# Moving the transpositions of cross-attention from the even steps to the odd steps

## What was changed

Each of the eight transpositions is issued in an odd step, between that step's products and the weighted sum. Their order and the waits before them are changed to match, and ScalarE's copies and VectorE's normalisations, additions and norm statistics move to the steps that fit the new places. Number and size of the instructions on TensorE stay the same.

```diff
             def one_transpose(u, q, s, first, last):
 
                 more = not (last and q > 1)
-                if s == 0 and not (first and q == 0) and not (last and q == 3):
-                    pe.wait_ge(opsT_ready, TILES * (u + 1) + 4)
+                start, end = first and q == 0, last and q == 3
+                if s == 1 and not start and not end:
+                    pe.wait_ge(avn_ready, 2 * u - 1)
                     transpose_operands(u + 1, (q + 1) % 4, 4)
-                if s == 2 and not (first and q == 0):
-                    if last and q == 3:
+                if s == 3 and more:
+                    pe.wait_ge(opsT_ready, TILES * (u + 2))
+                    if start:
+                        pe.wait_ge(mT_ready, 1)
+                    transpose_operands(u + 2, (q + 2) % 4, 0)
+                if s == 5 and more:
+                    pe.wait_ge(opsT_ready, TILES * (u + 2) + 1)
+                    transpose_operands(u + 2, (q + 2) % 4, 1)
+                if s == 7 and not start:
+                    if more:
+                        pe.wait_ge(opsT_ready, TILES * (u + 2) + 2)
+                    elif not end:
+                        pe.wait_ge(opsT_ready, TILES * (u + 2))
+                    else:
                         pe.wait_ge(avn_ready, 2 * u - 1)
+                    transpose_weighted(u - 1, 1)
+                if s == 9 and more:
+                    if start:
+                        pe.wait_ge(opsT_ready, TILES * (u + 2) + 2)
                     else:
-                        pe.wait_ge(opsT_ready, TILES * (u + 2))
-                    transpose_weighted(u - 1, 1)
-                if s == 4 and more:
-                    wait(pe, avn_ready, 2 * u)
-                    wait(pe, mT_ready, u + 1)
-                    transpose_operands(u + 2, (q + 2) % 4, 0)
-                if s in (6, 8) and more:
-                    i = s // 2 - 2
-                    pe.wait_ge(opsT_ready, TILES * (u + 2) + i)
-                    transpose_operands(u + 2, (q + 2) % 4, i)
-                if s == 10 and not (last and q == 3):
+                        pe.wait_ge(avn_ready, 2 * u)
+                    transpose_operands(u + 2, (q + 2) % 4, 2)
+                if s == 11 and not end:
                     if more:
                         pe.wait_ge(opsT_ready, TILES * (u + 2) + 3)
                     else:
-                        wait(pe, avn_ready, 2 * u)
+                        pe.wait_ge(avn_ready, 2 * u)
                     transpose_max(u + 1, (q + 1) % 4)
-                if s == 12:
-                    if last and q == 3:
+                if s == 13 and more:
+                    pe.wait_ge(mT_ready, u + 2)
+                    transpose_operands(u + 2, (q + 2) % 4, 3)
+                if s == 15:
+                    if more:
+                        pe.wait_ge(opsT_ready, TILES * (u + 2) + 4)
+                    elif not end:
+                        pe.wait_ge(mT_ready, u + 2)
+                    else:
                         pe.wait_ge(avn_ready, 2 * u)
-                    else:
-                        pe.wait_ge(mT_ready, u + 2)
                     transpose_weighted(u, 0)
-                if s == 14 and more:
-                    pe.wait_ge(avn_ready, 2 * u + 1)
-                    transpose_operands(u + 2, (q + 2) % 4, 3)
...
+                        if s == 7 and not (first and q == 0):
+                            normalise(u - 1, 1)
+                        if s == 15:
+                            normalise(u, 0)
...
                         for ahead, i in max_turns(first, q, s):
                             if not (last and q + ahead > 3):
                                 reduce_max(u + ahead, (q + ahead) % 4, i)
-                        if s == 3 and not (first and q == 0):
-                            normalise(u - 1, 1)
-                        if s == 4 and not (first and q == 0):
+                        if s == 0 and not (first and q == 0):
+                            add(u - 1, b if q else b - 1, (q - 1) % 4, 0)
+                        if s == 8 and not (first and q == 0):
                             add(u - 1, b if q else b - 1, (q - 1) % 4, 1)
...
-                        if s == 13:
-                            normalise(u, 0)
-                        if s == 14:
-                            add(u, b, q, 0)
```

More of the change, by code:

```diff
@@ L1253, in body @@
                                                  scale=X_SCALE).then_inc(exp_done[par], 1)
-                        if s == 0 and not (first and q == 0) and not (last and q == 3):
+                        if s == 1 and not (first and q == 0) and not (last and q == 3):
                             copy_queries(u + 1, (q + 1) % 4, 4)
-                        if s == 4 and more:
+                        if s == 3 and more:
                             copy_keys(u + 2, (q + 2) % 4)
-                        if s in (6, 8) and more:
-                            copy_queries(u + 2, (q + 2) % 4, s // 2 - 2)
-                        if s == 10 and not (last and q == 3):
+                        if s in (5, 9, 13) and more:
+                            copy_queries(u + 2, (q + 2) % 4, (s - 1) // 4)
+                        if s == 11 and not (last and q == 3):
                             copy_max(u + 1, (q + 1) % 4)
-                        if s == 14 and more:
-                            copy_queries(u + 2, (q + 2) % 4, 3)
             each_batch(act, body)
@@ L1313, in body @@
                         norm_of = (B - 1, B - 1, B - 1) if first else (b - 1, 0, B + b - 1)
-                        if stats_unit and s == 6 and not first:
+                        if s == 7 and not (first and q == 0):
+                            normalise(u - 1, 1)
+                        if s == 15:
+                            normalise(u, 0)
+                        if stats_unit and s == 9 and not first:
                             dve.wait_ge(added, 2 * u)
-                        if stats_unit and s == 14:
+                        if use_unit and s == 0:
                             dve.wait_ge(norm.stats_ready, norm_of[2] + 1)
@@ L1320, in body @@
                                 reduce_max(u + ahead, (q + ahead) % 4, i)
-                        if s == 3 and not (first and q == 0):
-                            normalise(u - 1, 1)
-                        if s == 4 and not (first and q == 0):
+                        if s == 0 and not (first and q == 0):
+                            add(u - 1, b if q else b - 1, (q - 1) % 4, 0)
+                        if s == 8 and not (first and q == 0):
                             add(u - 1, b if q else b - 1, (q - 1) % 4, 1)
-                        if stats_unit and s in (6, 8, 10, 12):
-                            norm.statistics(*norm_of[:2], tiles=[s // 2 - 3])
-                        if stats_unit and s == 14:
+                        if stats_unit and s in (9, 11, 13, 15):
+                            norm.statistics(*norm_of[:2], tiles=[(s - 9) // 2])
+                        if use_unit and s == 0:
                             norm.aggregate(norm_of[1])
@@ L1330, in body @@
                             norm.apply(dve, *norm_of, tiles=[s // 2 - 3])
-                        if s == 13:
-                            normalise(u, 0)
-                        if s == 14:
-                            add(u, b, q, 0)
             each_batch(dve, body)
+            add(UNITS - 1, B - 1, 3, 0)
             normalise(UNITS - 1, 1)
```

## The program it belongs to

```python
qh = q.reshape(b, s, KVH, G, D).transpose(0, 2, 3, 1, 4)
kh = k.reshape(b, s, KVH, D).transpose(0, 2, 1, 3)
vh = v.reshape(b, s, KVH, D).transpose(0, 2, 1, 3)
scores = jnp.einsum('bkgsd,bktd->bkgst', qh, kh) * scale
attn = jax.nn.softmax(scores, axis=-1) / DROPOUT
out = jnp.einsum('bkgst,bktd->bkgsd', attn, vh)
...
x = _layernorm(x + _L0_xattn_ref(x, ctx_512, ctx_512), axis=-1)
```

## Baseline

| what | value |
|---|---|
| median of 3 runs (lowest, highest) | 2198.46 us (2197.83, 2201.05) |
| profiled execution: its time, its span | 2199.38 us, 2197.7 us |
| TensorE (PE) busy, whole span | 2087.7 us, 95% |
| from 1500 to 1580 us, busy: PE, VectorE (DVE), ScalarE (ACT) | 77.18, 73.36, 67.18 us of 80 |
| granted TensorE clock in that stretch | 1.00 of full speed |
| one reduction of maxima on DVE (L1275), mean | 683 ns |
| one normalisation on DVE late in the stage: reciprocal (L1281), product (L1283) | 0.26, 0.43 us |
| one unit, DVE's reciprocal of one unit to that of the next | 24.87 us (1504.68 to 1529.55), 23.74 us (1520.55 to 1544.29) |

### One profiled run, no edit

One profiled execution on the slowest core, in us unless ns is written; L12 is line 12 of the kernel. 1 busy time (PEld: TensorE's weight loads), 2 busy tenths in 40 slices (PEclk: granted clock), 3 DMA queues, 4 the chain that ended last, 5 costly groups with the idle time before them and its releaser, 6 DMA issues. The chain is left out here.

```text
span 2197.7 us, 32758 instructions
## 1 busy us (share of the span) xinstructions
PE 2087.7 (95%) x11316; PEld 1545.1 (70%) x11316; DVE 1539.1 (70%) x2451; ACT 974.7 (44%) x2236; POOL 548.3 (25%) x630
## 2 busy tenths in 40 slices
PE   7999999999999999999999977999999979999996
PEld 6787887887878887888888764434333357877774
DVE  4776776766767766767667775999999555555557
ACT  3444443443443434444444331788888832121110
POOL 3132241251251242242242113212222011111111
PEclk9999999999999999999999986999999999999998
DMA  4000100100100100100000000111110010000002
GB/s 153 1 1 10 35 1 11 34 1 11 34 10 1 34 10 1 34 10 17 19 10 1 1 1 15 24 24 29 25 29 18 7 30 29 14 29 23 20 14 77
DMA packets 58440, 46.55 MB, mean 21 GB/s; under 512 B 14416, under 2 KB 47184, under 8 KB 58320
## 3 DMA queue, kind: packets, MB, share of 16 engines
q1 hardware_dynamic: 58320, 44.85, 6.8%
HBM read 32.78 MB, written 4.19 MB: 17 GB/s over the span
## 5 line engine op out<-in xcount | busy, mean ns | idle before, releaser
L1275 DVE TENSOR_REDUCE x_nm<-x_ps 128x1 f32<-128x512 f32 x512 | 322.0, 683 | 27.7 <-PE x_ps L1084 25.6
L1252 ACT ACTIVATE x_prob<-x_ps 128x512 f32<-128x512 f32 x512 | 278.6, 604 | 62.9 <-PE x_ps L1106 62.4
L356 POOL TENSOR_TENSOR a_causal<-a_causal,a_mask 128x128 f32<-128x128 f32 x128 | 68.5, 545 | 594.2 <-ACT a_causal L618 592.7
L64 PE MATMUL a_ps<-a_vg_hi,a_xT_lo 128*128 128x512 f32 x512 | 209.2, 409 | 1.0 <-DVE a_vg_lo L810 1.0
L65 PE MATMUL a_ps<-a_vg_lo,a_xT_hi 128*128 128x512 f32 x512 | 200.2, 391 | 0.0
L66 PE MATMUL a_ps<-a_vg_hi,a_xT_hi 128*128 128x512 f32 x512 | 200.2, 391 | 0.0
L1084 PE MATMUL x_ps<-x_ks,x_qs 64*128 64x512 f32 x512 | 196.6, 478 | 2.7 <-DVE x_nm L1275 2.4
L1106 PE MATMUL x_ps<-x_qs,x_ks 64*128 64x512 f32 x512 | 185.1, 451 | 4.5 <-ACT x_prob L1252 4.4
L469 PE MATMUL a_ps<-a_right_hi,a_left 128*128 128x256 f32 (+2 forms) x512 | 166.4, 341 | 21.7 <-issue 16.5
L1084 PEld LDWEIGHTS x_ps<-x_ks,x_qs 64*128 64x128 f32 x512 | 84.0, 194 | 133.5 <-DVE x_nm L1275 83.8
L596 ACT CAST a_right_hi<-a_og 64x512 fp32r<-64x512 f32 x128 | 79.3, 619 | 194.4 <-DVE a_og L784 192.0
(11 more groups left out here) (159 smaller groups left out, 4597.0 us busy)
## 6 DMA issues: line engine op xcount, KB each, us to landing
a_raw_vg<-in_L_attn_Wv_dram SPq DMA_DIRECT2D x8, 512.0 KB, 4.1
a_raw_vg<-in_L_attn_Wg_dram SPq DMA_DIRECT2D x8, 512.0 KB, 6.3
a_raw_qks<-in_L_attn_Wo_dram SPq DMA_DIRECT2D x8, 512.0 KB, 3.6
out_dram<-acc SPq DMA_DIRECT2D x8, 512.0 KB, 3.3
x_ks<-x_ks SPq DMA_DIRECT2D x30, 128.0 KB, 2.3
x_xrows<-acc SPq DMA_DIRECT2D x13, 256.0 KB, 2.8
acc<-in_x_dram SPq DMA_DIRECT2D x3, 1024.0 KB, 9.8
f_raw_down<-in_L_ffn_down_w_dram SPq DMA_DIRECT2D x11, 256.0 KB, 2.9
```

The costliest lines, as they stand in the source:

```text
L64: pe.matmul(out, w_lo, x_hi, start=start, stop=False)
L1252: nc.scalar.activation(prob[:, s % 4, par, :], score_bank(q, s, par), ACT.Exp, scale=X_SCALE).then_inc(exp_done[par], 1)
L1275: nc.vector.tensor_reduce(nm[:, q % 2, i % 4, par, i // 4:i // 4 + 1], max_bank(u, q, i, par), AX.X, ALU.max, negate=True).then_inc(max_re ...
```

## A guess before measuring

TensorE was taken to set the pace in cross-attention. Longer turns and VectorE's stalls, less the vanished waits, gave 40 us for 13 units, plus 3, minus 3: 40 us more, 2238 us expected, 8 times in 10 between 2220 and 2250 us.

## Measured

Run time went up by 2.4%.

| kernel | median of the runs (lowest to highest) | ratio to before, 95% interval |
|---|---|---|
| before | 2198.32 us (2197.83 to 2201.05) | 1 |
| changed | 2251.33 us (2248.34 to 2258.94) | 1.0244 (1.0217 to 1.0270) |

The changed kernel is 53 us slower, just past the upper end of the forecast range. First, from the page of the changed kernel: the busy time of TensorE, and the groups of products with the idle time before them and its releaser.

What follows compares the result with a forecast made beforehand.

Steps and rivals of the forecast that it cites:

- The turn: Two steps of cross-attention on TensorE: from 2.91 us to about 3.3 us, as the pairs lose the gap between them.
- The stated reason: Scores and maxima have three banks each, four are written, so the fourth needs the first's bank, exponentiated or reduced.
- the late turn: Late in cross-attention before the change, two steps without a transposition: pairs last 1.72 us instead of 1.32 us.
- The vanished wait: TensorE's wait for the normalised tile in cross-attention goes: 6.4 us in a 280 us window, about 0.55 us a unit.
- The stall of VectorE: Steps 7 and 15: normalising ahead of the maxima, VectorE waits for a transposition that follows them; 0.5 us, twice a unit.
- The unit: Eight turns of cross-attention: 26.4 us, with VectorE's stalls 27.4 us, against a mean of 24.3 us before.
- The sum: Whole of cross-attention: 40 us for 13 full units, about 3 us added, 3 us taken off; 40 us more.
- the 13 full units: Cross-attention's units without the first and the last two: 3.1 us more each, 40 us together.
- turns that VectorE's norm work sets already: Cross-attention turns paced by VectorE's norm work before the change: 3 us taken off the added time.
- the first and the last two units: Cross-attention's units outside the 13 full ones: about 3 us more together.

## Looking back

### Why the prediction was right and wrong

The main cause: four score products and four maximum products now follow one another without a break, while each kind has only three PSUM banks. The fourth waits until ScalarE or VectorE has read the first. That makes a two-step turn 3.31 us long instead of 2.91 us, eight times a unit, 16 units. It is shown from both sides: with only the place of the transpositions put back, the turn was 2.91 us and the kernel took 2205.49 us; with only the place changed in the kernel before, the turn was 3.31 us and it took 2235.66 us, against 2251.33 us for the whole change and 2198.32 us before.

- **The turn** was forecast at about 3.3 us from a late turn of the kernel before without a transposition, and measured at 3.31 us. The stated reason held: with both readers shortened to half, and TensorE's work unchanged, the turn fell to 3.09 us. With only one of the two readers shortened it stayed at 3.28 to 3.30 us. That the pairs of the late turn took 1.72 us and those of the changed kernel 1.73 us is in part luck. The late turn was not a clean sample: its third maximum waited for a VectorE that was behind, as this line of the trace before shows.

```profile
1727.94 0.18 PEld L1084 LDWEIGHTS x_ps<-x_ks,x_qs 64*128 64x128 f32 x1 [0.40 <-DVE x_nm L1275]
```

- **The vanished wait** for the normalised tile was right: it is no longer among TensorE's waits. It was about half a microsecond a unit, a sixth of the 3.2 us (8 x 0.40) that the turns added.
- **The stall of VectorE**, which normalises ahead of the maxima and waits for a transposition that now comes after them, was put at 0.5 us twice a unit. It was 0.38 + 0.06 = 0.44 us: the turn after it took 3.69 us, the next 3.37 us. With the normalisation moved behind the maxima the kernel took 2240.87 us, 10.5 us less than the changed kernel.
- **The unit** without norm work was forecast at 27.4 us and took 27.46 and 27.37 us.
- **The sum is the step that failed**; three of its terms were too small, and one was missing. First, from these 27.4 us I subtracted 24.3 us, the mean of a unit without norm work and one that has the norm to apply, and got 3.1 us. Like against like, 27.4 - 23.75 is 3.65 us, which makes 47.5 us instead of 40 us over the 13 full units. Second, I took off 3 us for turns that VectorE's norm work sets already, as if such turns would not get longer. They did: the unit with the norm applied went from 24.88 to 29.19 us, 4.3 us more. Third, for the first and the last two units I added 3 us; what lies outside the 13 took 4.9 us more (54.4 - 49.5). Nothing was put down for the edge of the loop over batches, where a unit took 6.1 us more (32.23 against 26.09 us). Over the 13 full units the time between the same reciprocals on VectorE, one in each unit, rose from 317.4 to 366.9 us, 49.5 us, where the sum had 40 - 3 = 37 us. The median rose by 53 us instead of the forecast 40 us, and came out 1.3 us above the range of 2220 to 2250 us.

Why units with the norm applied did not hide the loss stands in the trace of the changed kernel:

```profile
1525.57 0.98 DVE L1300 TENSOR_TENSOR acc<-acc,x_avn 128x256 f32 x1
1526.47 1.26 DVE L122 TENSOR_SCALAR acc<-acc,norm_mv,norm_rstd  x1
...
1528.38 1.09 PE L1084 MATMUL x_ps<-x_ks,x_qs 64*128 64x512 f32 x2 [0.53 <-DVE x_nm L1284]
```

On VectorE an addition and an application of the norm now follow one another in the same step (in the kernel before, the addition came four steps earlier), so the reductions behind them start late, at 1527.65, and TensorE waits for their bank; this turn takes 4.42 us (1527.12 to 1531.54). With only half the columns reduced for the maxima, which unloads VectorE, a unit with the norm applied took 26.98 us instead of 29.19 us.

By ratio to the kernel before, the place alone cost 1.58%, the new distribution alone 0.28%, and the normalisation's place under the new one another 0.66% (1.0244 - 1.0178; about 0.5% by the medians); together 2.52%, against 2.44% measured for the whole. The three are not cleanly apart: the 0.28% was measured with the normalisations already ahead of the maxima. What part of the new distribution costs it was not isolated by a run. With only the place put back, the trace shows the loss in units with norm work (26.31 us against 24.88 us) and at the loop's edge; in the former the same addition and application of the norm stand one behind the other, and TensorE waits 1.07 us for the maxima behind them.

### What to carry to other kernels

When a producer fills a ring of buffers in bursts, count the burst against the ring: here a burst of four into three banks cost 0.40 us a turn, because the fourth waits for the start of the reader and one whole read, though both readers were idle for 0.8 us ahead of each turn. Other work of the producer belongs between the halves of a burst, not behind it, even if that leaves a small wait at its own inputs. And put an operation of a reader that waits for new work of the producer behind what it already has to read. The Trainium skill, page "Perfetto Trace Analysis", section "Optimization Strategy", says that the same gap recurring on the engine that should be busy can mean too few buffers for the next tile; this trace agrees: 0.25 us stand ahead of the fourth score in the turns shown, and 53 such waits make 14.9 us in 280 us.

### What was not expected

At the edge of the loop over batches the changed kernel took 32.23 us for a unit; before it was 26.09 us. The norm's statistics fall into this unit too, but they are not the reason: the unit of the last batch with the same statistics and no jump back to the loop's start took 27.57 us, and 24.66 us before. VectorE stood still for 1.84 us with nothing to wait for that the profile shows, just as two maxima were due, and TensorE then idled for 1.80 us. Timeline of the changed kernel, and under it the windows (length, busy us of PE, PEld, DVE, ACT, POOL, granted clock, DMA):

```profile
1595.85 1.29 DVE L1284 TENSOR_REDUCE x_nm<-x_ps 128x1 f32<-128x512 f32 x2 [1.84 <-issue]
...
1596.60 0.79 PE L1084 MATMUL x_ps<-x_ks,x_qs 64*128 64x512 f32 x1 [1.80 <-DVE x_nm L1284]
```

```profile
1597.00:1603.30 6.30, 6.30 (x25) 2.76 (x24) 3.91 (x8) 3.25 (x6) 0.00 (x0) 0.52 0.00 0
1603.30:1612.00 8.70, 8.14 (x54) 3.28 (x52) 5.90 (x12) 5.66 (x11) 0.00 (x0) 1.00 0.13 30
```

After that pause the granted clock was 0.52, the lower of TensorE's two levels (1.2 of 2.4 GHz) for nearly all of 6.3 us, before it came back to 1.00. In the kernel before, TensorE idled 0.95 us at this place and the clock stayed at 1.00. It is tempting to say that the longer gap brought on the fall, but the other traces do not bear that out. With the normalisations behind the maxima TensorE idled 2.05 us at this place and the clock stayed at 1.00; with only the place changed in the kernel before it idled 0.79 us, and the clock was 0.50 from 1593 to 1595 us. So the cause of the fall stays open. VectorE's standstill is in the traces of the changed kernel and of the five runs that keep its new places on VectorE (1.63 to 2.68 us, one of them with the normalisations moved behind the maxima), and not in the two with the old places; why was not tested.
